# One-core transformer tower in float32: a new order of the steps of every engine, and VectorE's column-sum step cut in two

## What was changed

The list `PLAN` is replaced by another that holds the same steps and one more, CI, so every engine's order changes, the hand-over order of the banks with it, and the largest lane goes from 12 to 17 (the store ST alone; all other lanes stay at 8 or below). The ring of hidden states grows with it from 14 to 19 groups. CH on VectorE is cut in two: its second half, from `m_c` on, is the step CI, and the wait for the earlier store of the norms stands there.

```diff
--- before.py
+++ after.py
@@ -28,14 +28,14 @@
 
 
 PLAN = """
-XS1:6 BN5:3 U:2b T6:5 WB0:5 L15:7 P11:7 D00:4 S:2 LG1:6 U16:7b C03:5 Z5:3 CH:2 P00:4 U02:4a L00:4 T4:3 VB:5 VP:5
-LG0:3 ET:2 G0:3 D01:4 U03:4b QK:5 LO7:6 T1:1 P01:4 KK:5 RS2:2 R1:3 HI6:5 D14:7 X:2 MX:5 LO2:2 RU:2 P12:7 D15:7
-L01:4 SC:5 FT:1 U17:7a RS6:5 PM:2 GT1:6 U10:6b GR:2 HI5:3 TF1:8 RS4:3 XA:5 XS0:3 H4:8 D16:7 P13:7 LO6:5 L16:7
-L02:4 LO3:2 R2:3 D17:7 CO:5 A:2 QQ:5 L03:4 U11:6a P02:4 TH1:6 GD1:7 PT:5 XT:1 L17:7 O:5 EX:5 RS5:3 D02:4 BN7:5
-P03:4 WB1:7 OU:5 T3:2 D03:4 RD3:2 PR:1 RD1:1 Z7:5 Y:2b U12:6a D10:6 HI3:2 LO5:3 D11:6 U13:6a YM:2 C11:7 PC:5
-L10:6 C01:4 ST:12 TF0:4 H0:1 BN2:1 V:2 C12:7 GA:0 HB:5 U14:6b AT:2 GT0:3 C13:7 T7:5 GD0:4 L11:6 C02:4 H2:4
-U15:6a D12:6 U00:3b TH0:3 SQ1:1 Z2:1 L12:6 P10:6 HI7:5 BN6:4 T2:1 RS7:5 L13:6 SQ4:2 D13:6 RS1:1 RD4:2 HI2:1
-L14:6 Z6:4 H1:2 U01:3a G1:5
+P00:4 D00:4 S:2 WB1:6 U02:4b CH:2 CI:2 T4:3 L15:7 ET:2 LG0:3 VB:5 U03:4a L01:4 RU:2 HI5:3 D01:4 HI6:5 WB0:3
+P01:4 R1:1 T6:5 LO5:4 L16:7 GT1:6 XS0:3 U17:7b T1:1 G0:3 KK:5 C01:5 P12:7 TH1:6 L02:4 VP:5 U10:6a GA:1 X:2 XA:5
+MX:5 QK:5 GT0:3 C11:8 D14:7 D15:7 P13:7 U11:6b PM:2 L03:4 SC:5 D16:7 CO:5 L17:7 C12:8 D17:7 XT:1 GR:2 FT:0 HB:6
+U12:6a R2:1 QQ:5 L10:6 LO3:2 P02:4 L11:6 C02:5 RS7:6 TH0:3 U00:3b RS1:2 C13:8 A:2 C03:5 O:5 EX:5 PT:5 BN7:5
+D02:4 OU:5 T3:2 D03:4 RS2:2 HI3:2 PR:1 P03:4 TF1:8 Y:2b U13:6a PC:5 D10:6 L12:6 D11:6 LO7:6 L00:3 RD1:1 V:2 AT:2
+U14:6a RD3:2 TF0:4 D12:6 YM:2 H0:1 H4:8 U15:6b BN2:1 GD0:2 RS4:3 T7:5 P10:6 Z7:5 U01:3a LO2:2 T2:1 RS6:5 RD4:2
+RS5:3 H2:4 GD1:5 D13:6 Z2:1 SQ1:1 L13:6 G1:5 BN6:4 LO6:5 ST:17 SQ4:2 HI7:5 H1:2 BN5:2 U:1b Z6:4 P11:6 Z5:2
+U16:6a L14:6 LG1:5 HI2:1 XS1:5
 """.split()
@@ -856,7 +856,6 @@
                     last.then_inc(z_ready[k], 1)
                 if step == "CH":
                     own.wait_ge(s_psum, g + 1)
-                    own.wait_ge(r_stored, 16 * g)
                     s_sum = p_on["S"][:, 0:P]
                     nc.vector.tensor_scalar(s_in[:, 1:L], s_sum, GROW, DECAY, ALU.mult, ALU.min).then_inc(d_own, own.one())
                     own.done()
@@ -866,8 +865,10 @@
                         own.done()
                         nc.vector.scalar_tensor_tensor(after[:, 1:L], before[:, 0:P], GROW, s_in[:, 1:L], ALU.mult,
                                                        ALU.add).then_inc(d_own, own.one())
-                    own.done()
-                    nc.vector.scalar_tensor_tensor(m_c[:], s_top[:, 0:P], DECAY, s_sum, ALU.min,
+                if step == "CI":
+                    own.wait_ge(r_stored, 16 * g)
+                    own.done()
+                    nc.vector.scalar_tensor_tensor(m_c[:], s_top[:, 0:P], DECAY, p_on["S"][:, 0:P], ALU.min,
                                                    ALU.add).then_inc(moved_on["S"][0], 1)
                     own.wait_ge(moved_on["S"][0], moved_on["S"][1]["S", g] + 1)
                     nc.vector.tensor_scalar(m_c[:], m_c[:], TINY, 1.0 / DECAY, ALU.max, ALU.mult).then_inc(d_own, own.one())
```

## The computation

```python
h = _L0_tok_ref(...)      # gather, project 66 -> 64, layer norm
h = h + _L0_attn_ref(_layernorm(h), E, Dx, Dy)
...
def step(carry, v_prev):                       # _L0_attn_ref, one token
    x_state, rho = carry
    x_t = X_DECAY * x_state + relu(v_prev @ Dx.T)
    x_t = x_t / jnp.maximum(jnp.sum(jnp.abs(x_t), axis=-1, keepdims=True), L1_EPS)   # column sums
    a_star = jnp.einsum('bdn,bn->bd', rho, x_t)
    y_t = relu(_ln(a_star) @ Dy.T) * relu(x_t)
    v_star = _ln(y_t @ E.T)
    rho_t = U_DECAY * rho + _ln(v_prev)[:, :, None] * x_t[:, None, :]
...
h = h + _L0_ffn_ref(_layernorm(h), ...)        # experts 64 -> 128 -> 64, exact gelu
h = h + _L1_attn_ref(_layernorm(h), ...)       # softmax attention, one head of 64
h = h + _L1_ffn_ref(_layernorm(h), ...)        # experts 64 -> 256 -> 64, exact gelu
...
for e in range(E):                             # both expert layers
    y = y + w_full[..., e, None] * (gelu(xn @ W1[e] + b1[e]) @ W2[e] + b2[e])
```

## Where the time went without the edit

| what | value |
|---|---|
| time, median of 3 (range) | 1566.06 us (1562.96 to 1568.91) |
| profiled execution: its time, its span | 1562.64 us, 1560.9 us |
| TensorE matmul busy | 1388.0 us, 89% of the span |
| VectorE, ScalarE, GpSimd busy | 1171.5 (75%), 861.9 (55%), 779.2 us (50%) |
| chain that ended last | TensorE 66%, VectorE 22%, issue 3%, DMA 3% |
| TensorE busy tenths, 40 slices | 1257789999999999999999999999999999999987 |
| granted TensorE clock, 40 slices | 9966889999999999999999999999999999999999 |
| TensorE's wait for `acc` (L979) at L703, 300 to 1440 us | 30.9 us in 26 waits, longest 1.2 |
| TensorE's wait for `part` (L979) at L703, 300 to 1440 us | 9.2 us in 20 waits, longest 0.8 |

### Profiler output for the unedited kernel

How to read it: one execution, slowest core, us unless ns; L and a number is a source line. 1 busy time by engine, 2 the same in 40 slices (tenths; PEclk the granted TensorE clock), 3 DMA queues, 4 the chain that set the end, 5 groups by cost and what they waited for, 6 DMA issues and landing times.

```text
span 1560.9 us, 25779 instructions
## 1 busy us (share of the span) xinstructions
PE 1388.0 (89%) x7648; PEld 898.0 (58%) x7648; DVE 1171.5 (75%) x4687; ACT 861.9 (55%) x1702; POOL 779.2 (50%) x944
## 2 busy tenths in 40 slices
PE   1257789999999999999999999999999999999987
PEld 1145566566666666566666666666666566666543
DVE  2244677888888788888888778888888877887663
ACT  0112346666656656666666656566565655566664
POOL 5423454555555454555555555565555545553331
PEclk9966889999999999999999999999999999999999
DMA  5001112222223222323323223332322213322222
GB/s 84 17 11 38 38 39 63 66 59 66 52 56 69 50 57 67 70 62 69 67 46 69 52 56 67 69 70 62 69 52 60 67 42 67 68 66 59 59 61 49
DMA packets 84222, 90.15 MB, mean 58 GB/s; under 512 B 42226, under 2 KB 45106, under 8 KB 84082
## 3 DMA queue, kind: packets, MB, share of 16 engines
q1 hardware_dynamic: 73122, 82.87, 24.2%
q0 software_dynamic: 4096, 4.20, 1.5%
q10 hardware_dynamic: 6864, 1.44, 0.7%
HBM read 83.04 MB, written 5.44 MB: 57 GB/s over the span
## 4 chain that ended last, share of the span: by engine, by line
PE 66%; DVE 22%; issue 3%; DMA 3%; POOL 2%; ACT 1%; SPq 0%; POOLq 0%; DVEq 0%; ACTq 0%
PE p_y L703 19%; PE p_h L587 13%; PE p_h L588 11%; PE p_t L582 6%; PE p_a L636 4%; PE p_a L649 4%; DVE live L1010 2%; PE p_a L606 2%; DVE s_b L867 2%; DVE part L979 2%; PE p_b L673 2%; DVE pm L893 2%; DVE acc L979 1%; DVE s_a L867 1%; PE p_b L628 1%
## 5 line engine op out<-in xcount | busy, mean ns | idle before, releaser
L802 ACT ACTIVATE hid<-p_h,f_b 128x512 f32<-128x512 f32 x768 | 479.3, 687 | 181.3 <-PE p_h L588 180.6
L571 POOL TENSOR_TENSOR acc<-acc,part 128x512 f32<-128x512 f32 x192 | 245.5, 1279 | 423.9 <-DVE part L979 423.9
L703 PE MATMUL p_y<-hid,f_w 128*64 128x512 f32 x1536 | 403.4, 626 | 47.5 <-DVE acc L979 37.2
L587 PE MATMUL p_h<-xs,f_w_hi 128*128 128x512 f32 x768 | 346.7, 451 | 7.4 <-ACT hid L802 7.4
L588 PE MATMUL p_h<-xs,f_w_lo 128*128 128x512 f32 x768 | 315.7, 411 | 0.0
L587 PEld LDWEIGHTS p_h<-xs,f_w_hi 128*128 128x128 f32 x768 | 150.9, 196 | 158.0 <-issue 72.3
L703 PEld LDWEIGHTS p_y<-hid,f_w 128*64 128x64 f32 x1536 | 85.7, 137 | 168.8 <-issue 100.1
L508 POOL TENSOR_TENSOR split<-z,split 128x256 fp32r<-128x256 f32 x128 | 94.8, 741 | 156.6 <-ACT split L736 156.6
L588 PEld LDWEIGHTS p_h<-xs,f_w_lo 128*128 128x128 f32 x768 | 152.8, 199 | 22.5
L854 DVE TENSOR_SCALAR z<-h_ring,st,rs 128x64 f32<-128x64 f32 x512 | 128.8, 316 | 44.5 <-POOL rs L558 39.2
L979 DVE SCALAR_TENSOR_TENSOR part<-p_y,f_b,wb 128x512 f32<-128x512 f32 x192 | 142.2, 740 | 22.0 <-PE p_y L703 21.8
(11 more groups left out here) (191 smaller groups left out, 2386.9 us busy)
## 6 DMA issues: line engine op xcount, KB each, us to landing
wb<-gates SPq DMA_DIRECT2D x128, 512.0 KB, 6.3
r_b<-norms SPq DMA_DIRECT2D x32, 258.0 KB, 3.2
gates<-gt SPq DMA_DIRECT2D x256, 4.0 KB
out<-h_ring SPq DMA_DIRECT2D x32, 128.0 KB, 6.6
xin<-in_L_tok_h_q,idx_all POOLq DMA_INDIRECT x128, 2.5
st_w1b<-in_L_ffn_W ACTq DMA_DIRECT2D x2, 512.0 KB
f_w<-in_L_ffn_W SPq DMA_DIRECT2D x3, 256.0 KB
st_w1a<-in_L_ffn_W SPq DMA_DIRECT2D x2, 256.0 KB
```

Of the source, the lines that this page charges most:

```text
L571: nc.gpsimd.tensor_tensor(acc[layer][q][:], acc[layer][q][:], part[layer][:, p % 2, :], ALU.add).then_inc(acc_ready[layer][p], 1)
L587: nc.tensor.matmul(dst, hi, moving, start=True, stop=False)
L703: last = nc.tensor.matmul(p_y[half * D:half * D + D, :], (w.f0_w2, w.f1_w2)[layer][:, 2 * p + half, c, :], hid[layer][:, s % (HID0, HID1)[ ...
L802: last = nc.scalar.activation(hid[layer][:, s % bufs, half, :], p_h[pair][:, half, :], ACT.Gelu, bias=(w.f0_b1, w.f1_b1)[layer][:, 2 * p + ...
```

## Expected

TensorE was taken to bound the steady state, 96% busy at clock 0.97. Of at best 3 us a round, 1.6 us over 28 rounds was counted, 45 us, giving 1520 us (1484 to 1564 us eight times in ten).

## Timing with the edit

The edit cost 5.5% of the run time.

| what | before | after |
|---|---|---|
| time, median (range) | 1566.6 us (1562.96 to 1568.91) | 1652.0 us (1643.21 to 1663.47) |
| ratio to before, 95% interval | | 1.0552 (1.0483 to 1.062) |
| profiled execution: its time, its span | 1562.64, 1560.9 us | 1651.57, 1649.8 us |
| TensorE matmul busy | 1388.0 us, 89% | 1431.9 us, 87% |
| VectorE, ScalarE, GpSimd busy | 1171.5, 861.9, 779.2 us | 1180.5, 869.2, 795.3 us |

The account below looks back on a forecast made before the run.

Parts of the forecast that it names:

- The gain that it counted: At D01, TensorE's 1.19 us wait for P00 and about 3 us of lower clock go; 1.6 us a round counted, 45 us.
- The step that failed: With GT1 ahead of kt, GT0 and P13 ahead of pm, D14 and A come within some tenths of a microsecond of inputs.
- The strongest way to the other side: If two of T7, T2, U wait 1.2 us behind ScalarE, rounds grow about 1 us, near 1595 us; slower overall 0.14.
- The lane of the store and the cut of CH in two: Store alone goes to lane 17, waiting for nothing; the split moves only a wait on a store finished long before.
- Fill and drain: Start and end of the kernel: they keep their depth, since only the store is pushed to lane 17.

## Looking back

### Why the prediction was wrong

It forecast 1520 us, 45 us faster, and the kernel took 1652.0 us.

**The gain that it counted was real.** It said that TensorE's wait of 1.19 us a round would go, and with it the stretch at the lower clock. That wait stood at D01, a down-projection, and was for VectorE's P00, the step that empties its bank and that stood behind the ten operations of the column-sum step CH. In the changed kernel the wait is gone. Moved alone in the kernel before, P00 ahead of CH made it 1516.69 us, 47.6 us less than the 1564.24 us measured beside it; the prediction had counted 45. Not all of that is P00's place alone, since in that run CH also fell clear of GpSimd's work.

**The step that failed** was "counted out with these durations, D14 and A come within some tenths of a microsecond of their inputs". D14, another down-projection, did. A, the matmul on what VectorE's masking step PM makes, waits 2.9 us in nearly every round (70.1 us in 26). The order ahead of PM was counted rightly; the durations were not. They were read from the trace of before as if they belonged to the operations, and they belong to the operations together with what GpSimd does at that moment. `nmax`, a scaling of four numbers a partition, took 0.17 us there with GpSimd elsewhere, and takes 1.60 us beside GpSimd's sums; in the gate step GT0, which the new order puts ahead of PM, `eq` went from 0.23 to 0.90 us and `wt` from 0.23 to 0.78. That is 2.65 us on the one chain of VectorE that A hangs on. Where GpSimd was moved out of the way, A's wait was 0.26 us, some tenths as counted. The trace of before had shown it: two of three like operations in CH at 0.65 and 1.25 us against 0.30, beside GpSimd. The prediction took CH's 4.5 us as its size.

**The main cause of the measured time** is this collision, in the place where it now falls: GpSimd's sums C11 and C12 and its bias addition HB run beside `nmax` and the gate step ahead of PM, A waits 2.9 us a round, and the mean granted clock falls from 0.97 to 0.94. A round grows by 3.1 us, half of it idle time of TensorE and half the lower clock. With the three moved in GpSimd's order alone, and VectorE's, TensorE's and ScalarE's left as changed, the kernel took 1526.3 us instead of 1652.0, near what was forecast, with A's wait at 0.26 us and the clock at 1.00. With GpSimd left as it is, but GT0 behind PM and layer 1's gate stores ahead of layer 0's on SyncE, it took 1512.91 us, with `nmax` still at 1.6 us: in the changed order the lengthening does harm only on that chain.

**The second limit that it did not see** is the gates' way through DRAM. GT0 behind PM without the change on SyncE gave 1627.61 us, since P10 then waited 4.0 us a round for weights whose store and load stood behind layer 0's in SyncE's order. In the changed kernel this chain has almost no slack: P10 already waits for it in 8 of 26 rounds, 6.2 us in all, and A's wait hides that.

**The strongest way to the other side** was put at ScalarE's steps HI7, HI2 and ET, in front of the transposes T7 and T2 and the matmul U, at about 1595 us. Those waits stayed small: in 1,200 us TensorE waited 1.2 us for split halves, on GpSimd's part of them, and not at all for ET's output; 4.2 us more fell on `at_in`, another ScalarE step's output. Its mechanism, a wait that brings the lower clock, was right in most rounds (16 of 23), and its place was wrong. **The lane of the store and the cut of CH in two** did nothing that shows, as was said. **Fill and drain** hold about 12 us of the loss that was not followed; with GT0 behind PM and the gate stores early, on the same lanes, they took no longer than in the kernel before (466.2 against 467.1 us outside 25 rounds).

### What to carry to other kernels

A duration read from a trace holds for the neighbours that it had there. Before an order is counted out, look for operations of one form with two lengths, see what the other engines did beside the long ones, and count the new place with the long one if the same neighbour can fall there. When a search over orders brings a loss, look first at the chain that feeds the new wait for operations that grew, before the order of the engine that waits; moving the neighbour can then be the smallest cure: here three steps of GpSimd took 1652.0 us to 1526.3. And a cure may uncover the next chain: with one wait removed, look at which semaphore was nearly late.

### What the runs showed of the hardware

VectorE's operations on data in SBUF can last until a GpSimd operation beside them ends, whatever their own size: scaling four numbers a partition took 0.17 us alone, 0.26 us beside the end of a gather's issue, and 1.60 us beside that and the sum of 1.27 us that followed it; comparing `vp` with zero in the kernel before 0.14 us at best and 1.91 at the median; and a 128x128 multiply-add 0.29 against 1.25 us. The time shows as the length of VectorE's operation and not as a wait, so the list of waits is silent on it. Operations with one tensor in PSUM, PM and the P steps among them, kept their length. The Trainium skill, "SBUF — State Buffer", section "Who interferes with whom", says that a VectorE instruction with two SBUF inputs, or one in a two-port mode such as `tensor_scalar` can enter, contends with a GpSimd instruction that reads SBUF, and that the later one is blocked until the first is done. The trace agrees for operations of both kinds: `nmax` and `wt` can be of the second, `eq` and `s_b` (one of CH's multiply-adds) are of the first, and each ended within 0.2 us of GpSimd's operation. One thing goes beyond that sentence: `nmax` stood waiting since the gather, yet the sum, which began 0.29 us after it, went first. GpSimd can lose too. Its sums kept 1.26 to 1.30 us in the changed kernel from 300 to 1380 us, but at 1444.82 us, beside VectorE's scan X, one took 2.12 us.

TensorE's granted clock went with the waits of a round, but not by one fixed rule: with 1.19 us at D01 its mean was 0.97, with 2.9 us at A 0.94, with 2.4 us at the down-projection behind P10 0.97, and with 0.26 us at A or 0.85 us at G0 it was 1.00. The same 2.9 us came with 1.00 in 7 of 23 rounds and with 0.86 to 0.96 in the other 16.
